# A graph network's edge loop: when the counts, the dense product and the self rows are done

## The chip, the cores and the metric

One core of a Trainium2 chip runs the kernel. The metric is device time in microseconds, the median of several executions; lower is better. The kernel before takes 2227.5 us (three runs, 2227.31 to 2227.76).

## What is computed

There are N = 6250 nodes with 128 features and E = 206,250 directed edges, sorted by target, each with a vector of 128 attributes. Cut to what matters (`src` and `dst` are the two ends of each edge):

```
# layer 0
msg  = relu(x[src] + edge_attr @ We.T + be)
aggr = segment_sum(msg, dst, N)
h    = (1 + eps) * x + aggr
h    = relu(batchnorm(h @ W1.T + b1)) @ W2.T + b2
x    = layernorm(x + relu(layernorm(h) * ln_g + ln_b + x))
# layer 1
x    = layernorm(x + segment_sum(x[src] @ W, dst, N) + x @ W_self)
```

## The kernel before, in words

**Edges.** The edges are taken in 202 groups of 1024, one per step g. For each group, GpSimd gathers the rows of the sources (`group(g)`, eight indirect DMAs at L683) into one of three buffers `xg`, and it may overwrite a buffer once the segment sum of the group three before is done. TensorE transposes the attributes (L1404), multiplies them by `We` (L1414, `project`), DVE adds the gathered rows (L1134), ScalarE applies relu (L772) and TensorE sums the messages into a window of 40 nodes with a one-hot matrix (L1425, `segments`). DVE adds that window to `acc` (L1121, `sums`), whose columns are nodes.

**Nodes.** Once the edges of a chunk of up to 4 x 128 nodes are done, the chunk passes through 18 stages (`stage`), each on one engine; they are spread over the three positions of the steps that follow, one or two per position. The last stages split the new features into three bf16 parts (`parts_r`), and write "self rows", `x + x @ W_self`, to the DRAM tensor `self_rows` (L580).

**Counts and dense product.** Layer 1 has no second pass over the edges. While the edges of layer 0 run, the kernel counts how many edges lead from each node to each node. A count group covers 32 target nodes against all sources, and there are 196. For each, DVE builds two one-hot matrices (L1152, L1154, `one_hots`), TensorE multiplies them in four parts of four matmuls (L1462, `count`) into `psC`, ScalarE copies them out (L791), and the counts go to DRAM. Their pace is `CRATE` groups per step from step 7. The aggregate of layer 1 is then (features x counts), a dense product in blocks: one block is 128 source nodes against a slab of 512 targets, three matmuls (L1526, `dense`), one per bf16 part. A piece is the counts of one (slab, chunk) pair, loaded by SP into one of four buffers (`load_piece`, L570); a run is up to three pieces of one slab that accumulate in one PSUM bank. When a run ends, DVE adds the bank to `acc` (L1166, L1168, `run_add`), in the step behind the one in which it ended.

**What sets the order.** `Plan` writes the order at build time. `counts_at` deals the count groups to steps, `nodes_at` the stages, and `dense_at` fills `blocks[g]`: it goes through the steps, gives each a number of blocks (`budget`: 7, 5 or 3 in a step with 0, 1 or 2 count groups, 4 after the last edge), and takes the slab with most ready chunks for the next run. A run that ends in step g lets the next begin in step g + 1, since all use bank `psD`. Each engine then runs its own fixed list of each step. TensorE: counts, transposes, stages, a third of the blocks, `project`, a third, `project`, a third, `segments`. DVE: `sums(g-1)`, `adds(g)`, stages, `run_add`, the one-hot matrices of the next step. SP: attributes of group g + 2, then pieces, then self rows to store. Every wait holds up what stands behind it on its engine.

**The end.** After the last edge step come the steps that hold only dense blocks (the drain), then `verdict()`, a check of the index ranges, and then the slabs: for each of 13, the final dense blocks (in the rotation `psD`, `psC`, `psC`, `psT`), `run_add`, eight products with `Wm` (L1607), `rows_in` (L1310), which adds the self rows that SP loaded (`load_slab`, four buffers in the attribute buffers `ea`, refilled behind each `store_slab`), squares on ScalarE, and on DVE the scaling (L1325), then the store to `out`. The final blocks of each slab are those of the last chunk, which is one tile of 128 nodes.

## Time and profile before

| | |
|---|---|
| median of three runs | 2227.5 us |
| the profiled execution's own time | 2223.57 us |
| its span, first to last instruction | 2221.7 us |
| mean granted TensorE clock | 0.919 |
| TensorE matmul busy | 1842.4 us |
| GpSimd busy | 1561.5 us |
| DVE busy | 1190.1 us |
| ScalarE busy | 909.9 us |

How to read it: busy times do not add up to the span, since engines work beside each other. The granted clock is a share of full speed: TensorE runs at one of two levels, 2.4 and 1.2 GHz, and 0.919 is the mean over the execution. Idle time of an engine matters only where another waits for it; "issue" before an instruction is time in which its engine waited for nothing that the profile shows.

### The profile page before, as it was taken

What the parts mean: (1) busy time and instruction counts of PE and PEld (TensorE: products, weight loads), DVE (VectorE), ACT (ScalarE), POOL (GpSimd) and SP (SyncE); (2) the same over time, 40 slices, a digit from 0 to 9 for tenths busy, and PEclk for the clock granted to TensorE, in tenths of its full rate; (3) what the DMA queues carried; (4) which work ended last, traced back from release to release, by engine and by line L of the source; (5) the groups of instructions that cost most, each with busy time, mean ns of one, the idle gap of its engine ahead of it and who ended that gap; (6) DMA issues with size and microseconds to landing.
All of it is one profiled execution on the core that took longest, in us unless ns stands there. A gap on an engine that the chain in (4) does not pass through costs nothing. (4 is left out here: it accounts for less than half of the span.)

```text
span 2221.7 us, 37400 instructions
## 1 busy us (share of the span) xinstructions
PE 1842.4 (83%) x13947; PEld 1515.2 (68%) x13947; DVE 1190.1 (54%) x1841; ACT 909.9 (41%) x1881; POOL 1561.5 (70%) x1642
## 2 busy tenths in 40 slices
PE   5587877887877888887798899898899998788685
PEld 4577767767776767777687677777677766666543
DVE  6565655755655655655665655665665622312425
ACT  2254444544544445444444444454444422222203
POOL 6777777777777777777777777777777777766300
PEclk9788888898898999998999999999999999899898
DMA  7555555555465556565566667566586765566356
GB/s 218 169 155 158 163 159 168 168 159 182 145 185 186 172 169 216 176 189 160 162 210 198 190 195 242 188 208 215 172 236 216 225 181 156 155 172 178 98 126 159
DMA packets 356442, 398.70 MB, mean 179 GB/s; under 512 B 126142, under 2 KB 290490, under 8 KB 355618
## 3 DMA queue, kind: packets, MB, share of 16 engines
q1 hardware_dynamic: 287586, 208.46, 31.8%
q0 software_dynamic: 52544, 108.57, 18.1%
q10 hardware_dynamic: 16128, 79.21, 9.3%
q8 instruction: 116, 1.90, 0.4%
q14 instruction: 68, 0.56, 0.1%
HBM read 306.54 MB, written 89.55 MB: 178 GB/s over the span
## 5 line engine op out<-in xcount | busy, mean ns | idle before, releaser
L683 POOL DMA_INDIRECT xg<-x_plus_be,src_all x1568 | 1494.5, 953 | 506.4 <-issue 470.5
L791 ACT CAST cb_r<-psC 128x392 f16<-128x392 f32 x784 | 370.1, 488 | 576.5 <-PE psC L1462 560.2
L1414 PE MATMUL psM<-WeT,eaT 128*128 128x128 f32 x3232 | 489.6, 301 | 113.5 <-DVE xg L1134 111.6
L1414 PEld LDWEIGHTS psM<-WeT,eaT 128*128 128x128 f32 x3232 | 455.1, 215 | 144.6 <-issue 130.5
L1526 PE MATMUL psD<-pn,parts_r 128*128 128x512 f16 (+1 forms) x1884 | 468.7, 388 | 74.4 <-DVE acc L1168 63.4
L1462 PE MATMUL psC<-lr 128*128 128x196 f16 x3136 | 399.2, 258 | 22.0 <-DVE lr L1154 22.0
L767 ACT COPY eaT<-psT 128x512 f32<-128x512 f32 x404 | 235.7, 583 | 440.4 <-PE psT L1404 439.2
L1425 PEld LDWEIGHTS psT<-hot,xg 128*128 128x128 f32 x3232 | 388.9, 194 | 15.2 <-issue 3.8
L1134 DVE TENSOR_TENSOR xg<-psM,xg 128x512 f32<-128x512 f32 x404 | 259.3, 683 | 235.6 <-DMA xg<-x_plus_be,src_all 235.4
L1425 PE MATMUL psT<-hot,xg 128*128 128x40 f32 x3232 | 385.5, 280 | 0.0
L1404 PE MATMUL psT<-ident,ea 128*128 128x128 f32 x1616 | 274.1, 296 | 125.3 <-DVE acc L1121 72.3
L1121 DVE TENSOR_TENSOR acc<-acc,psT 128x40 f32 x202 | 39.3, 195 | 615.7 <-PE psT L1425 609.4
L1526 PEld LDWEIGHTS psD<-pn,parts_r 128*128 128x128 bf16 x1884 | 180.8, 102 | 248.0 <-DVE acc L1168 78.5
L1154 DVE TENSOR_TENSOR lr<-psI,keyd 128x3136 f16<-128x3136 f16 x196 | 348.6, 1778 | 0.0
L1404 PEld LDWEIGHTS psT<-ident,ea 128*128 128x128 f32 x1616 | 192.6, 150 | 208.6 <-issue 130.6
L1462 PEld LDWEIGHTS psC<-lr 128*128 128x128 f16 x3136 | 302.7, 107 | 34.1 <-DVE lr L1154 23.1
L772 ACT ACTIVATE xg<-xg 128x512 f32<-128x512 f32 x404 | 257.0, 636 | 137.9 <-DVE xg L1134 137.6
L1152 DVE TENSOR_TENSOR lr<-psI,keyd 128x2048 f16<-128x2048 f16 x196 | 238.6, 1217 | 50.6 <-PE psC L1462 43.0
L977 DVE TENSOR_TENSOR hot<-dst_all,psI 128x320 f32<-128x320 f32 x201 | 95.9, 477 | 0.1
L683 POOL DMA_INDIRECT xg<-in_x,src_all x48 | 51.6, 1076 | 15.0 <-issue 14.2
L1168 DVE TENSOR_TENSOR acc<-acc,psD 128x512 f32<-128x512 f32 (+1 forms) x60 | 38.6, 644 | 40.2 <-PE psD L1526 40.2
L891 ACT ACTIVATE win<-lr 128x128 f16<-128x128 f32 (+1 forms) x49 | 14.5, 297 | 64.7 <-DVE lr L1310 64.7
(157 smaller groups left out, 555.5 us busy)
## 6 DMA issues: line engine op xcount, KB each, us to landing
ea<-in_edge_attr SPq DMA_DIRECT2D x202, 512.0 KB
counts<-cb_r ACTq DMA_DIRECT2D x98, 784.0 KB
pn<-counts SPq DMA_DIRECT2D x132, 512.0 KB
xg<-x_plus_be,src_all POOLq DMA_INDIRECT x1568
pn<-counts SPq DMA_DIRECT2D x12, 384.0 KB
pn<-counts SPq DMA_DIRECT2D x35, 128.0 KB
pn<-in_x SPq DMA_DIRECT2D x2, 1536.0 KB, 15.2
x_plus_be<-pn SPq DMA_DIRECT2D x2, 1536.0 KB
```

The costliest lines, as they stand in the source:

```text
L683: pool.indirect_dma_start(rows_[:, j, :], None, table, bass.IndirectOffsetOnAxis(ap=index[:, j:j + 1], axis=0)).then_inc(signal, 16)
L767: nc.scalar.copy(eaT[h][:, :, :], psT[:, :].rearrange("p (j e) -> p j e", j=JH)).then_inc(s_eaT, 1)
L772: nc.scalar.activation(m, m, ACT.Relu).then_inc(s_msg, 1)
L791: nc.scalar.copy(to, psC[q % 2][:, 0:2 * KEYS].rearrange("p (b t d) -> p b t d", b=2, d=BD)).then_inc(c_ev, 1)
L1134: nc.vector.tensor_add(m, psM[h][:, :].rearrange("p (j d) -> p j d", j=JH), m).then_inc(s_pre, 1)
L1152: nc.vector.tensor_tensor(Lh[b].rearrange("p t (c u) -> p t c u", u=DUPW), table(tab_l, P), spread(0, P), ALU.is_equal)
L1154: nc.vector.tensor_tensor(Rh[b].rearrange("p t (c u) -> p t c u", u=DUPW), table(tab_r, KEYS), spread(1, KEYS), ALU.is_equal).then_inc(c_h ...
L1404: ins = nc.tensor.transpose(psT[:, j * P:(j + 1) * P], ea_sb[b][:, h * JH + j, :], ident[:, :])
L1414: ins = nc.tensor.matmul(psM[h][:, j * D:(j + 1) * D], eaT[h][:, j, :], WeT[:, :], start=True, stop=True)
L1425: ins = nc.tensor.matmul(psA[:, 0:W], xg[g % XB][:, j, :], hot[g % 2][:, j, :], start=j == 0, stop=j == J - 1)
L1462: ins = nc.tensor.matmul(psC[q % 2][:, i * KEYS:(i + 1) * KEYS], Lh[b][:, m, :], Rh[b][:, m, :], start=t == 0, stop=t == TW - 1)
L1526: ins = nc.tensor.matmul(bank_of[r][:, 0:m * PD].rearrange("p (g f) -> p g f", f=PD), a, pc[:, :, k, :], start=st_, stop=sp_)
```

## The change

Four things are changed. Count groups go at 1.6 per step rather than 1.2. The budget of dense blocks is worked out from a time of TensorE: a step has 9.6 us, 5.7 of which the group of edges takes, 1.7 each count group, 0.6 each stage of TensorE, and a block takes 0.66; a rest of up to 2.0 is carried over. From two steps behind the last count group, runs rotate over the three banks `psD`, `psC[0]` and `psC[1]`, and a bank is free for a run if its last run did not end in the same step. Self rows get a place of their own for each of the 13 slabs (six in `lr`, six in `cb_r`, where the counts' buffers were, and one in the attribute buffer), and eleven are loaded in SP's list of the last eleven edge steps. And the last two chunks, one tile of 128 and one of 106 nodes, are one piece of two blocks per slab, in the finals.

```diff
-CRATE = 1.2
+CRATE = 1.6
+LAST = 2
+PE_STEP = 9.6
+PE_GROUP = 5.7
+PE_COUNT = 1.7
+PE_BLOCK = 0.66
+PE_NODE = 0.6
+BANKS = 3
...
     def budget(self, g):
+        nodes = sum(k in (0, 2, 4, 14, 16) for p in range(POS) for c, k in self.due.get((g, p), []))
         if g >= self.G:
-            return 4
-        n = len(self.cgs[g])
-        return (7, 5, 3)[n]
+            return PE_STEP - PE_GROUP
+        return PE_STEP - PE_GROUP - PE_COUNT * len(self.cgs[g]) - PE_NODE * nodes
+
+    def banks(self, g):
+        return 1 if g < self.cg_step[-1] + 2 else BANKS
...
-        g = spare = 0
-        self.first_run = {}
-        last_c = self.C - 1
-        while any(c != last_c for s, c in left) or cur:
+        g, spare = 0, 0.0
+        last_c = self.C - LAST
+        self.bank = []
+        ended = [-1] * BANKS
+        turn = 0
+        while any(c < last_c for s, c in left) or cur:
             room = self.budget(g) + spare
-            spare = 0
-            while room > 0:
+            while room >= PE_BLOCK:
                 if not cur:
-                    if self.blocks.get(g):
-                        spare = min(room, 3)
+                    n = self.banks(g)
+                    if ended[turn % n] >= g:
                         break
...
                     if not best:
                         break
+                    self.bank.append(turn % n)
                     cur = self.start(slab, best, left)
                 self.blocks.setdefault(g, []).append(cur.pop(0))
-                room -= 1
+                if not cur:
+                    ended[turn % n] = g
+                    turn = (turn + 1) % n
+                room -= PE_BLOCK
+            spare = min(room, 2.0)
             g += 1
         self.final = {}
         self.tail = max(g, self.last_node + 1, self.G)
+        self.chunks.append((self.chunks[last_c][0], sum(n for t, n in self.chunks[last_c:])))
         for s in range(self.SL):
-            cs = sorted(c for t, c in left if t == s)
+            left -= {(s, c) for c in range(last_c, self.C)}
             self.final[s] = len(self.runs)
-            self.blocks["final", s] = self.start(s, cs, left)
+            self.blocks["final", s] = self.start(s, [self.C], left)
...
-        YR = 4
-        ys = [ea_sb[k // 2][:, (k % 2) * 4:(k % 2) * 4 + 4, :] for k in range(YR)]
+        EARLY = 11
+        ys = [lr[:, (4 + k) * 512:(5 + k) * 512] for k in range(6)] + [cb_r[:, k * 512:(k + 1) * 512] for k in range(6)]
+        ys = [y.rearrange("p (t d) -> p t d", d=D) for y in ys] + [ea_sb[0][:, 0:4, :]]
...
-        tail_banks = [psD, psC[0], psC[1], psT]
+        run_banks = [psD, psC[0], psC[1]]
+        tail_banks = run_banks + [psT]
...
-            k_ = (r_ - plan.final[0]) % 4 if r_ >= plan.final[0] else 0
+            k_ = (r_ - plan.final[0]) % 4 if r_ >= plan.final[0] else plan.bank[r_]
...
+            def load_slab(k, s):
+                sp.wait_ge(S["st"], 16 * (k * C + chunk_of_slab[s] + 1))
+                sp.dma_start(ys[s][0:slab_blocks(s)[1], 0:slab_blocks(s)[0], :],
+                             slab_rows(y_dram, s)).then_inc(t_y[max(0, s - EARLY + 1)], 16)
...
                 for c in y_at.get(g, []):
                     store_y(c)
-            def load_slab(k, s):
-                if s >= YR:
-                    sp.wait_ge(T["z"], k * SL + s - YR + 1)
...
+                if G - EARLY <= g < G:
+                    if g == G - EARLY:
+                        sp.wait_ge(c_ev, 4 * CG)
+                        for b in range(2):
+                            sp.wait_ge(c_st[b], 16 * len(range(b, PAIRS, 2)))
+                    load_slab(0, g - G + EARLY)
...
-                for s in range(min(YR, SL)):
+                for s in range(0 if k else EARLY, SL):
                     load_slab(k, s)
...
                         store_slab(k, s - 2)
-                        if s - 2 + YR < SL:
-                            load_slab(k, s - 2 + YR)
...
-                dve.wait_ge(t_y[s % YR], k * loads_of(s, YR) + ring(s, YR))
+                if s < EARLY:
+                    dve.wait_ge(t_y[0], 16 * EARLY * (k + 1))
+                else:
+                    dve.wait_ge(t_y[s - EARLY + 1], 16 * (k + 1))
...
-                    if r == plan.final[0]:
+                    if bank_of[r] is not psD:
+                        pe.wait_ge(c_ev, 4 * CG)
+                    if bank_of[r] is psT:
                         pe.wait_ge(s_acc, G)
-                        pe.wait_ge(c_ev, 4 * CG)
-                    pe.wait_ge(S["p2"], max(plan.runs[r][1]) + 1)
+                    pe.wait_ge(S["p2"], min(max(plan.runs[r][1]) + 1, C))
```

## Rows read from the trace of the kernel before

**Rows 1.** The page's first part: busy us (share of the span) xinstructions of each engine.

```profile
PE 1842.4 (83%) x13947; PEld 1515.2 (68%) x13947; DVE 1190.1 (54%) x1841; ACT 909.9 (41%) x1881; POOL 1561.5 (70%) x1642
```

**Rows 2.** Groups of instructions: count | busy us, mean ns of one | idle before, releaser.

```profile
L683 POOL DMA_INDIRECT xg<-x_plus_be,src_all x1568 | 1494.5, 953 | 506.4 <-issue 470.5 <-PE psT L1425 35.8
...
L1154 DVE TENSOR_TENSOR lr<-psI,keyd 128x3136 f16<-128x3136 f16 x196 | 348.6, 1778 | 0.0
...
L1134 DVE TENSOR_TENSOR xg<-psM,xg 128x512 f32<-128x512 f32 x404 | 259.3, 683 | 235.6 <-DMA xg<-x_plus_be,src_all 235.4
...
L1152 DVE TENSOR_TENSOR lr<-psI,keyd 128x2048 f16<-128x2048 f16 x196 | 238.6, 1217 | 50.6 <-PE psC L1462 43.0 <-ACT keyd L780 7.5
...
L1497 PE MATMUL psN<-Ws_sb,pn 128*128 128x128 f32 (+1 forms) x98 | 14.5, 291 | 1.4 <-ACT pn L824 1.4
...
L1210 DVE TENSOR_TENSOR pn<-pn,rows 128x512 f32<-128x512 f32 (+3 forms) x14 | 8.8, 630 | 0.5
```

**Rows 3.** Windows: stretch, its us, busy (xinstructions) per engine, PEclk, DMA share, GB/s.

```profile
60.60:1089.00 1028.40, 829.95 (x6432) 731.76 (x6432) 602.05 (x855) 480.16 (x957) 779.62 (x816) 0.90 0.55 170
...
1370.00:1776.00 406.00, 371.92 (x2918) 302.66 (x2918) 241.46 (x346) 188.45 (x382) 304.14 (x320) 0.97 0.68 209
1776.00:2067.00 291.00, 252.14 (x1645) 185.58 (x1645) 72.88 (x165) 66.49 (x123) 210.56 (x221) 0.91 0.57 167
2067.00:2116.00 49.00, 32.02 (x211) 26.03 (x210) 25.43 (x80) 11.36 (x26) 15.22 (x16) 0.78 0.32 90
...
2137.00:2174.00 37.00, 30.05 (x132) 12.18 (x132) 6.09 (x10) 0.00 (x0) 0.00 (x0) 1.00 0.62 138
2174.00:2189.00 15.00, 11.90 (x76) 7.97 (x77) 10.41 (x26) 5.40 (x35) 0.00 (x0) 1.00 0.82 172
```

**Rows 4.** Waits of the whole span: who waited for whom, us in total, times, longest.

```profile
POOL xg L683 <- PE psT L1425: 35.8, 26, 6.8
...
PE psD L1526 <- DVE acc L1168: 63.4, 49, 6.6
```

**Rows 5.** Windows of two steps with dense blocks only, and of a two-count step.

```profile
1880.50:1896.30 15.80, 13.33 (x116) 12.66 (x116) 4.24 (x10) 4.46 (x8) 11.93 (x13) 0.89 0.52 153
...
1425.60:1434.60 9.00, 8.88 (x77) 7.80 (x77) 5.45 (x9) 5.26 (x12) 6.87 (x8) 1.00 0.54 176
```

**Rows 6.** Timeline of GpSimd: start us, us, engine, line; the last gather.

```profile
2093.11 0.95 POOL L683 DMA_INDIRECT xg<-x_plus_be,src_all  x1 [0.31 <-issue]
```

**Rows 7.** Timeline of step 198 [idle before, releaser].

```profile
2073.26 3.98 PE L1526 MATMUL psD<-pn,parts_r 128*128 128x512 f16 x9 [5.08 <-DVE acc L1168]
...
2078.96 0.18 DVE L1231 RECIPROCAL st<-st 128x3 f32<-128x3 f32 x1 [4.69 <-ACT st L818]
```

**Rows 8.** Timeline of the drain and the slabs.

```profile
2115.67 0.20 DVE L1121 TENSOR_TENSOR acc<-acc,psT 128x40 f32 x1 [4.01 <-PE psT L1425]
...
2137.24 5.35 PE L1526 MATMUL psD<-pn,parts_r 128*128 128x512 f16 x24 [0.78 <-DVE acc L1168]
...
2176.21 0.38 PE L1592 MATMUL psN<-ident,fcol 128*1 128x128 f32 x2
...
2178.21 0.82 PE L1526 MATMUL psD<-pn,parts_r 106*128 106x512 f16 x3 [1.40 <-DVE acc L1168]
...
2184.93 1.05 PE L1607 MATMUL psM<-Wm_sb,acc 128*128 128x128 f32 x8
...
2194.89 0.69 DVE L1310 TENSOR_TENSOR lr<-psM,ea 128x512 f32<-128x512 f32 x1 [0.50 <-issue]
...
2196.38 0.68 DVE L1168 TENSOR_TENSOR acc<-acc,psD 128x512 f32<-128x512 f32 x1
...
2208.88 0.69 DVE L1310 TENSOR_TENSOR lr<-psM,ea 128x512 f32<-128x512 f32 x1 [1.62 <-DMA ea<-self_rows]
...
2211.56 0.29 DVE L1310 TENSOR_TENSOR lr<-psM,ea 106x128 f32<-106x128 f32 x1 [1.11 <-DMA ea<-self_rows]
```

More of the change, by code:

```diff
@@ L398, in program @@
         T = {n: sem(f"t_{n}") for n in ["w", "z", "sq", "v", "sd", "rs", "o"]}
-        t_y = [sem(f"t_y{b}") for b in range(YR)]
+        t_y = [sem(f"t_y{b}") for b in range(3)]
         t_out = [sem(f"t_out{b}") for b in range(ZR)]
@@ L466, in program @@
                         for plane in (1, 0) for a in range(0, BT, 4)]
-        chunk_of_slab = [max(c for c, (t, n) in enumerate(plan.chunks) if t * P < min(N, (s + 1) * SLAB))
+        chunk_of_slab = [max(c for c, (t, n) in enumerate(plan.chunks[:C]) if t * P < min(N, (s + 1) * SLAB))
                          for s in range(SL)]
@@ L606, in _ @@
                     store_y(c)
-            def load_slab(k, s):
-                if s >= YR:
-                    sp.wait_ge(T["z"], k * SL + s - YR + 1)
-                sp.wait_ge(S["st"], 16 * (k * C + chunk_of_slab[s] + 1))
-                sp.dma_start(ys[s % YR][0:slab_blocks(s)[1], 0:slab_blocks(s)[0], :],
-                             slab_rows(y_dram, s)).then_inc(t_y[s % YR], 16)
+                if G - EARLY <= g < G:
[4 more added lines that the diff above has]
+                    load_slab(0, g - G + EARLY)
             def store_slab(k, s):
@@ L1311, in rows_in @@
                                      psM[s % 2][0:r, 0:n_ * D].rearrange("p (t d) -> p t d", d=D),
-                                     ys[s % YR][0:r, 0:n_, :]).then_inc(T["z"], 1)
+                                     ys[s][0:r, 0:n_, :]).then_inc(T["z"], 1)
             def variance(k, s):
```

## The prediction

> **What bounds the kernel now.** I read the page first [rows 1]: TensorE is busy 83% of the span and GpSimd 70%. Neither share says what sets the time, so the groups of instructions come next [rows 2]. One gather takes GpSimd 953 ns, and 470.5 us of its idle time, 0.30 us before each of 1568 gathers, are "issue", in which it waits for nobody. Eight gathers make a group, one group per step: 8 x (0.953 + 0.30) = 10.0 us. That is a clock for the whole loop, if nobody holds it up. The windows show whether somebody does [rows 3]. From 60.6 to 1089 us GpSimd issues 816 gathers in 1028.4 us, 1.260 us each, 10.08 us per group. From 1370 to 1776 it is 320 in 406 us, 10.15 per group; from 1776 to 2067 it is 221 in 291 us, 10.53 per group. So the first half runs at the gathers' pace and the end of the loop does not. The waits say who is in the way [rows 4]: GpSimd waits 35.8 us for TensorE's segment matmul (it wants its `xg` buffer back), 26 times; at 0.3 us of ordinary issue time each, 8 us of these are no wait, so 28 us are lost. And TensorE itself waits 63.4 us before dense matmuls for the addition that empties `psD`, the only bank dense runs use inside the loop.
>
> Where TensorE is late is seen in the last steps. In step 198 [rows 7] its dense matmuls stand 5.08 us behind DVE's `run_add`, which is queued on DVE behind a node stage; ACT and the reciprocal of the next stage (4.69 us) then wait in turn behind TensorE. The last gather is issued by 2094.06 [rows 6] and the last segment sum ends at 2115.87 [rows 8], 21.8 us behind it. From there three pieces follow: the drain of dense blocks (to the start of the first final block at 2178.21: 62.3 us), the thirteen slabs (first final block to the last `rows_in` at 2211.56: 33.4 us), and the last squares, scaling and stores (10.1 us to the end of the span, 2221.7).
>
> **Which work moves.** Running the two planners by hand gives integers and no times. Counts: 196 groups, finished in step 170 before, in step 129 after. Dense blocks (three matmuls each): before 98 in steps 40 to 103, 101 in 104 to 129, then 4.1 per step to 170, 6.2 per step from 171 to 201 in lumps of 10 and 2, and 69 in the drain; after 78, 42, then 5.5 per step, even, from 131 to 201, and 92 in the drain. Tiles 47 and 48 become one piece of two blocks per slab, so the finals hold 26 blocks rather than 13. Total blocks are unchanged (637).
>
> **Counts at 1.6, steps 7 to 129.** Nothing is added, 1.6 counts rather than 1.2 stand in a step. DVE: the two one-hot builds are 1217 + 1778 ns, 3.0 us a count [rows 2]; a step of two counts gives 6.0, two additions of 0.68 [rows 2] and some 0.7 of short work, 8.1 us, one of one count 5.1. TensorE: the step of 1425.6 to 1434.6 us [rows 5] holds 77 matmuls, the 40 of the edge work, 28 of counts and 9 dense ones, and takes 9.0 us. A mean step is then about 0.6 x 9.0 + 0.4 x 7 = 8.2 us; node stages, per chunk of 16.5 steps some 11 us of DVE (13 operations like L1210's 0.63 us, the rest short), make it 8.9, and the clock of 0.90 [rows 3] about 9.3 at most. That is under 10.08: the gathers hide it, as they hide today's. Bounds: 0 us if so; if the chain count -> one-hot -> segment sum bound instead, 10.5 us a step or more, 123 x 0.4 = 50 us lost. I take 0, being nearest to the row of a real two-count step, and 2 us of stalls where a node stage falls into such a step (three `xg` buffers let TensorE fall some 20 us behind the gathers; it stands at about 10).
>
> **Dense by TensorE's time, three banks.** Steps 181 and 182 of before, 1880.5 to 1896.3 [rows 5], hold 116 matmuls = 2 x 40 + 36 dense in 15.8 us: 7.9 us a step at 6 blocks, no counts, clock 0.89, and with one bank wait still in it. After step 131 every step is like that: 7.9, plus node stages (five per chunk like L1497's, 14.5 / 14 = 1.04 us [rows 2], or less: 4 us, 0.3 a step) and their waits, under 9. Under 10.08 again, so the 28 us of GpSimd's waits go, save about 2. What is late next is the gather itself, and nothing under it can be had. The bank wait goes because the bank wanted was closed three runs earlier. Bound from the other side: 10.53, today's pace of that stretch, which would leave all 28 us in place.
> The end of the loop: gathers end at 2094.06 - 28 + 2 + 2 = 2070. Behind them the chain was 21.8 us; the 5.08 us that step 198 loses to one bank goes [rows 7], leaving 16.7; its checks, a string of DVE work, and the doubled node stages stay. Segment sums end at 2086.7 rather than 2115.9: 29.2 us earlier. Bounds for this term: 36 (no leftover stall, a chain of 14) and 12 (the stalls halved, chain unchanged).
>
> **Drain.** Before, 69 blocks, worth 68.2 full ones since slab 12 is narrow; a full block is 5.35 / 8 = 0.669 us [rows 8]. 68.2 x 0.669 = 45.6 of the 60.3 us up to the verdict's matmul at 2176.21 [rows 8]; the rest is bank waits of 0.78 us per run (14 of them, 10.9 us [rows 8]) and 3.8 of slow clock and node matmuls at its start. After: 92 blocks worth 83.3, 55.7 us, plus the same 3.8, no bank waits: 59.5. Gain 0.8 us. What three banks give is spent on the 23 blocks that the planner leaves for the drain. A piece of four blocks (512 KB) is then eaten every 2.68 us, 196 GB/s; the stretches of [rows 3] show 138 GB/s at a DMA share of 0.62 in this very drain and 209 at 0.68 inside the loop, so it should be fed. If only the 172 GB/s of 2174 to 2189 came, a piece would take 3.05 us, 21 x 0.37 = 8 us more. I take 0.
>
> **Self rows in 13 places.** Eleven loads move from the slab loop to SP's queue of steps 191 to 201; each issue is about 0.5 us there, behind the attribute load of its step and ahead of the next step's, which is wanted a step later: hidden, and their waits (counts stored, chunk 10 stored) were met long before. In the slab loop DVE waited for these loads, 1.62 us before slab 11's addition [rows 8], and a slab took (2211.56 - 2194.89) / 6 = 2.78 us. DVE's own work is 2.17 (2194.89 to the end of the addition at 2197.06). Without the loads TensorE is late next: with two blocks per final, 6 x 0.223 + 1.05 for eight products [rows 8] = 2.40 us a slab, and the first slabs lose the lead that single blocks gave them. 12 x 2.40 + 1.7 = 30.5 against 33.4: 2.9 us. Bounds: 5.5 (DVE's 2.17 decides) and -2 (both engines alternate).
>
> **A page against the row.** In the drain before, with one bank, the granted clock is 1.00, that is 2.4 GHz, and in the first slabs, on four banks, 1.00 too [rows 3]; inside the dense stretch of the loop it is 0.91. The Trainium skill (TensorE: Matmul & The Clock Gate, "A second HAM failure mode: psum-queue depth-cycling") warns that cycling through PSUM banks can make the clock oscillate. By it three banks would cost what they save; by the row of four banks they would cost nothing. The row is of this kernel, so it decides, and what is left of the rule is the second rival.
>
> **The sum.** 29.2 + 0.8 + 2.9 = 32.9 us. The profiled execution took 2223.57 for a span of 2221.7; it becomes 2190.7. The median of the runs, 2227.5, is 3.9 above it: 2194.6. I forecast 2194.
>
> **Rivals.**
> (1) The end of the loop stays late. For: step 198's length is partly the DVE chain of stages and checks, which the change leaves alone. Against: both long waits in it hang on the dense bank. Then term one is 14, not 29: 2209. Chance 0.17.
> (2) TensorE binds from step 131 on, by its clock (the slower side). 7.9 us at 0.89 is 7.0 at full clock and 14.1 at 1.2 GHz; with 0.5 for stages and waits. It decides once the mean step passes 10.08, a mean clock under 0.74, and the kernel is slower than before once it passes about 10.5, near 0.70. At the lowest clock of [rows 3], 0.78 over 2067 to 2116, it would be 9.5 and hidden; for a price I suppose 0.66, as far again below: 11.1 us, 71 x 1.0 = 71 us lost, 2265. For: the clock falls after waits, and there will be a wait for the gather in each step. Against: 0.90 in the first half with longer waits. Chance 0.03.
> (3) Counts at 1.6 bind steps 7 to 129. For: in a two-count step a one-hot build cannot start before the last count of the step before it, and the segment sum stands behind it on DVE. Against: the 9.0 us step of [rows 5], with nine dense matmuls in it. At 10.5 us: 2194 + 50 = 2244, slower; at 10.25, 2215, still faster. Chance 0.06, half of it each.
> (4) The drain is fed too slowly: 2202, by the 8 us above. Chance 0.12.
> (5) The loads were no limit and two-block finals cost: slabs at 2.9, 12 x 0.5 = 6 us: 2200. Chance 0.1.
>
> **How the numbers follow.** The forecast as it stands has 0.5, its own range 2184 to 2203. With (1), (4) and (5) the range is 2180 to 2216; that leaves out the high ends of (2) and (3) and some of the low side. A measurement of this kernel tells 0.2%, 4.5 us, from no change. Faster 0.93, same 0.01, slower 0.06, from (2), (3) and a little for what I have not seen.
>
> **What would show it.** Windows: gathers at 10.1 us per group in every stretch to the end of the loop; GpSimd's wait for the segment matmul under 10 us; dense waits for DVE's additions under 10 us in the whole run. Last segment sum at about 2087. Drain of 60 us with no DMA as releaser. In the slabs no wait for `self_rows`, 2.4 us each, TensorE's products as releaser. It is wrong if GpSimd's time per group rises above 10.2 before step 130 (counts) or after it (clock or stages), or if the drain is longer than 65 us.

## The result, and the profile after

The changed kernel takes 2190.35 us (median of four runs, 2187.83 to 2192.89) beside 2227.4 us for the kernel before in the same runs: a ratio of 0.9837, 95% interval 0.982 to 0.9854. The forecast was 2194. The profiled execution took 2188.39 us for a span of 2186.7.

The span before and after, cut at the same events (us from the start of the span; all from the two traces):

| | before | after | step to the next, before / after |
|---|---|---|---|
| last gather ends | 2094.1 | 2060.2 | 21.8 / 21.8 |
| last segment sum ends (DVE) | 2115.9 | 2082.0 | 60.3 / 61.9 |
| verdict's matmul | 2176.2 | 2143.9 | 2.0 / 2.4 |
| first final block | 2178.2 | 2146.3 | 33.4 / 30.1 |
| last `rows_in` | 2211.6 | 2176.4 | 10.2 / 10.3 |
| end | 2221.7 | 2186.7 | |

So 35.0 us went: 33.9 up to the last gather, nothing on balance in the chain behind it (which hides a gain and a loss of about 4 us, see below), -2.0 (a loss) up to the first final block, 3.2 in the slabs, -0.1 behind them.

The page, beside [rows 1 and 2]: busy time and instructions of each engine, then the chain of work that ended last, then groups of instructions (count | busy us, mean ns | idle us before them and what ended it).

```profile
PE 1810.9 (83%) x13947; PEld 1514.6 (69%) x13947; DVE 1189.3 (54%) x1831; ACT 896.9 (41%) x1881; POOL 1556.7 (71%) x1642
...
POOL 58%; issue 20%; PE 14%; DMA 4%; DVE 3%; ACT 0%; SPq 0%; DVEq 0%; POOLq 0%
...
L706 POOL DMA_INDIRECT xg<-x_plus_be,src_all x1568 | 1490.0, 950 | 477.9 <-issue 471.2
...
L1553 PE MATMUL psC<-pn,parts_r 128*128 128x512 f16 (+2 forms) x1005 | 243.1, 382 | 2.5 <-DMA pn<-counts 2.5
L1553 PE MATMUL psD<-pn,parts_r 128*128 128x512 f16 (+2 forms) x888 | 221.5, 380 | 27.6 <-DVE acc L1191 17.9
```

The chain is now 58% gathers and 20% "issue", mostly the 0.30 us between two gathers. The gather's idle time is 477.9 us, of which 471.2 is that issue time: 6.7 us are left for TensorE, where there were 35.8 [rows 4]. The dense matmuls are split over `psC` and `psD`, and those into `psC` never wait for an addition.

The waits (time, times, longest), beside [rows 4]:

```profile
PE psD L1553 <- DVE acc L1191: 17.9, 4, 7.8
PE psD L1553 <- DVE acc L1189: 9.7, 4, 5.3
POOL xg L706 <- PE psT L1451: 6.7, 22, 0.3
```

Before, TensorE waited 63.4 us for the bank behind one of the two additions of `run_add` and 9.9 behind the other, 73.3 in all; now it is 17.9 and 9.7, together 27.6. All of it is into `psD`: 25.8 us before 1370 us, where one bank is still in use, none from there to the end of the drain, and 1.8 before the first final block. GpSimd's longest wait for the segment matmul is 0.3 us, the ordinary issue time.

The windows, beside [rows 3] (stretch, its length, PE, PEld, DVE, ACT, GpSimd busy us and instructions, granted clock, DMA share, GB/s):

```profile
60.60:1089.00 1028.40, 845.80 (x7024) 762.31 (x7025) 713.27 (x933) 545.98 (x1129) 779.08 (x819) 0.91 0.59 183
1370.00:1776.00 406.00, 355.31 (x2389) 269.44 (x2389) 120.15 (x266) 102.95 (x188) 307.56 (x323) 0.98 0.63 184
1776.00:2067.00 291.00, 241.01 (x1612) 190.69 (x1612) 85.62 (x205) 68.31 (x128) 215.28 (x227) 0.91 0.58 169
2100.00:2140.00 40.00, 37.54 (x192) 17.66 (x190) 5.08 (x8) 0.00 (x0) 0.00 (x0) 0.96 0.68 175
```

First row: 819 gathers where 816 stood, with a third more counts in each step, so the counts stay hidden. Second: 323 gathers in 406 us, 1.257 us each, where 320 stood. Third: 227 where 221 stood, though the last 7 us of this stretch now lie behind the last gather. The fourth row is a piece of the drain.

Step 198 in the timeline (start, us, engine, line, operation, count, [idle before <- releaser]), beside [rows 7]:

```profile
2034.19 1.29 DVE L1157 TENSOR_TENSOR xg<-psM,xg 128x512 f32<-128x512 f32 x2 [4.36 <-DMA xg<-x_plus_be,src_all]
...
2039.52 0.52 ACT L838 ACTIVATE pn<-pn 128x384 f32<-128x384 f32 x1 [8.29 <-DVE pn L1246]
2039.94 0.61 ACT L795 ACTIVATE xg<-xg 128x512 f32<-128x512 f32 x1
...
2041.08 1.16 PE L1440 MATMUL psM<-WeT,eaT 128*128 128x128 f32 x8 [1.96 <-ACT eaT L790]
...
2042.37 1.83 DVE L1101 TENSOR_REDUCE viol<-dst_all 128x1 f32<-128x1616 f32 x1
...
2044.48 3.47 PE L1451 MATMUL psT<-hot,xg 128*128 128x40 f32 x16
...
2046.24 2.55 DVE L1110 MEMSET thr<- 1x184 f32 x13
...
2049.68 0.18 DVE L1144 TENSOR_TENSOR acc<-acc,psT 128x40 f32 x1
2050.01 1.09 PE L1430 MATMUL psT<-ident,ea 128*128 128x128 f32 x4 [2.05 <-DVE acc L1144]
...
2059.22 0.95 POOL L706 DMA_INDIRECT xg<-x_plus_be,src_all  x1 [0.30 <-issue]
...
2081.80 0.20 DVE L1144 TENSOR_TENSOR acc<-acc,psT 128x40 f32 x1 [3.67 <-PE psT L1451]
```

The 5.08 us for a dense bank is gone. What is left, from the adds of step 198 at 2034.19 to the next step's transposes at 2050.01, is some 16 us, where a gather group needs 10. Two chains run side by side in it. On DVE, the adds, a node stage, the checks from L1101 on, whose MEMSETs end near 2049, and then the segment sum stand in one list. On ScalarE, the relu of this step's messages (L795, 0.61 us of work) is queued behind a node stage that waits 8.29 us for DVE's stage; the segment matmuls stand behind that relu, run slowly (3.47 us for 16) and end at 2047.95, 1.7 us before the sum.

Whether step 198 is shorter than before is best read from its adds to its segment sum, since the adds themselves wait 4.36 us for the gathered rows, which is the pace of the loop and no loss. Before, that is 2067.32 to 2087.2, 19.8 us; after, 2034.19 to 2049.9, 15.7 us. The three steps behind it, up to the last segment sum, went the other way, from 28.7 to 32.1 us. The windows of both parts, before and then after (columns as above):

```profile
2067.30:2087.20 19.90, 11.46 (x64) 7.45 (x64) 13.89 (x45) 3.35 (x7) 9.88 (x11) 0.83 0.29 89
2087.20:2115.90 28.70, 20.39 (x146) 18.58 (x146) 11.34 (x35) 8.01 (x19) 5.33 (x6) 0.74 0.34 90
...
2034.20:2049.90 15.70, 10.70 (x44) 7.70 (x44) 13.84 (x44) 2.65 (x6) 11.74 (x14) 0.65 0.48 140
2049.90:2082.00 32.10, 26.20 (x149) 19.73 (x150) 11.42 (x35) 8.01 (x19) 8.13 (x8) 0.82 0.36 96
```

In step 198 DVE has the same work, 13.9 and 13.8 us, and now fills 88% of the step with it. In steps 199 to 201 TensorE is busy 5.8 us more: the plan gives them 13 full dense blocks, where the plan before gave 12 of which 11 were of the narrow slab 12, worth 3.3 full ones.

### The profile page after: what moved, and what is told of

It is laid out like the page before. It is cut to its first block, busy times and chain, and to the rows that moved or that the text cites. A ratio compares the mean times of both kernels' runs of the same rounds, so it can differ in the third digit from the quotient of the medians.

```text
span 2186.7 us, 37374 instructions
## 1 busy us (share of the span) xinstructions
PE 1810.9 (83%) x13947; PEld 1514.6 (69%) x13947; DVE 1189.3 (54%) x1831; ACT 896.9 (41%) x1881; POOL 1556.7 (71%) x1642
## 4 chain that ended last, share of the span: by engine, by line
POOL 58%; issue 20%; PE 14%; DMA 4%; DVE 3%; ACT 0%; SPq 0%; DVEq 0%; POOLq 0%
POOL xg L706 57%; DMA xg<-x_plus_be,src_all 4%; PE psM L1440 3%; PE psC L1553 3%; PE psD L1553 3%; PE psT L1451 2%; PE psC L1488 1%; PE psT L1430 1%; DVE xg L1157 1%; POOL lr L738 1%; DVE parts_r L1034 1%; DMA ea<-in_edge_attr 1%; PE psM L1634 0%; DMA out_rows<-lr 0%; DVE lr L1177 0%
## 5 line engine op out<-in xcount | busy, mean ns | idle before, releaser
L706 POOL DMA_INDIRECT xg<-x_plus_be,src_all x1568 | 1490.0, 950 | 477.9 <-issue 471.2
L1440 PEld LDWEIGHTS psM<-WeT,eaT 128*128 128x128 f32 x3232 | 450.0, 213 | 170.9 <-issue 152.4
L814 ACT CAST cb_r<-psC 128x392 f16<-128x392 f32 x784 | 354.1, 490 | 323.9 <-PE psC L1488 313.8
L790 ACT COPY eaT<-psT 128x512 f32<-128x512 f32 x404 | 235.1, 582 | 605.8 <-PE psT L1430 598.0
L1488 PE MATMUL psC<-lr 128*128 128x196 f16 x3136 | 364.5, 255 | 13.3 <-DVE lr L1177 13.3
L795 ACT ACTIVATE xg<-xg 128x512 f32<-128x512 f32 x404 | 256.6, 635 | 192.0 <-DVE xg L1157 184.0
L1488 PEld LDWEIGHTS psC<-lr 128*128 128x128 f16 x3136 | 293.4, 104 | 21.7 <-DVE lr L1177 14.0
L1175 DVE TENSOR_TENSOR lr<-psI,keyd 128x2048 f16<-128x2048 f16 x196 | 239.3, 1221 | 71.1 <-PE psC L1488 63.4
L1553 PE MATMUL psC<-pn,parts_r 128*128 128x512 f16 (+2 forms) x1005 | 243.1, 382 | 2.5 <-DMA pn<-counts 2.5
L1553 PE MATMUL psD<-pn,parts_r 128*128 128x512 f16 (+2 forms) x888 | 221.5, 380 | 27.6 <-DVE acc L1191 17.9
L1553 PEld LDWEIGHTS psC<-pn,parts_r 128*128 128x128 bf16 (+1 forms) x1005 | 100.8, 102 | 89.1 <-issue 13.6
L1553 PEld LDWEIGHTS psD<-pn,parts_r 128*128 128x128 bf16 (+1 forms) x888 | 85.5, 101 | 89.7 <-DVE acc L1191 18.8
## 6 DMA issues: line engine op xcount, KB each, us to landing
pn<-in_x SPq DMA_DIRECT2D x2, 1536.0 KB, 13.4
```

Of the source, the lines that this page charges most:

```text
L706: pool.indirect_dma_start(rows_[:, j, :], None, table, bass.IndirectOffsetOnAxis(ap=index[:, j:j + 1], axis=0)).then_inc(signal, 16)
L790: nc.scalar.copy(eaT[h][:, :, :], psT[:, :].rearrange("p (j e) -> p j e", j=JH)).then_inc(s_eaT, 1)
L795: nc.scalar.activation(m, m, ACT.Relu).then_inc(s_msg, 1)
L814: nc.scalar.copy(to, psC[q % 2][:, 0:2 * KEYS].rearrange("p (b t d) -> p b t d", b=2, d=BD)).then_inc(c_ev, 1)
L1175: nc.vector.tensor_tensor(Lh[b].rearrange("p t (c u) -> p t c u", u=DUPW), table(tab_l, P), spread(0, P), ALU.is_equal)
L1440: ins = nc.tensor.matmul(psM[h][:, j * D:(j + 1) * D], eaT[h][:, j, :], WeT[:, :], start=True, stop=True)
```

## The experiments

All runs are judged by their ratio to the kernel before, run beside them; the after kernel stands at 0.9837. Runs of one kernel spread over 5 us (2187.83 to 2192.89 above) and in three of the kernels below nearly 8, and the intervals of the ratios are 3 to 7 us to either side, so I read no difference under some 4 us between two medians. Smaller differences are read within the traces, from one event to the next.

### Each part alone, or left out

**rate12**: the counts back at their old pace, all else as changed.

```diff
-CRATE = 1.6
+CRATE = 1.2
```

> The changed kernel with counts at 1.2 per step again (the last in step 170), all else kept. The plan then leaves 177 blocks to the drain, 85 more than with 1.6. Theory (the counts' pace sets how early dense blocks may start, and each block that the loop can't take is paid in the drain): the loop still ends at the gathers' pace, last segment sum near 2082, and 85 x 0.669 = 57 us more in the drain: about 2247, slower than before. Rival (the three banks bring the gain, the pace is neutral): within 5 us of 2190.

Measured: 2226.24 us, ratio 1.0004 (0.9988 to 1.0019). All of the gain is gone, but not in the loop: the gathers end at 2061.3, as in the after kernel (2060.2). The even budget keeps the loop at the gathers' pace by itself. One bank is in use up to step 172 here, and TensorE waits 54.3 and 26.3 us for it, 80.6 in all, more than in the kernel before; GpSimd waits 7.9 us for TensorE all the same. The time is in the drain, 98.9 us rather than 61.9, TensorE busy all along:

```profile
POOL xg L706 <- PE psT L1451: 7.9, 18, 1.9
...
2080.00:2180.00 100.00, 97.38 (x547) 48.56 (x546) 15.62 (x41) 2.50 (x9) 0.00 (x0) 0.97 0.68 180
```

177 blocks are left for it, since counts end in step 170 and the even budget can't place in 30 steps what it could in 70. Those of slab 12 are narrow, so the 177 are worth 139.7 full ones; 56.4 more than after, by 0.669 us, is 37.7 us, and 37.1 came. I had the mechanism and too many full blocks in it, hence 2247.

**rate16only**: the kernel before with counts at 1.6 and nothing else.

```diff
-CRATE = 1.2
+CRATE = 1.6
```

> The kernel before with counts at 1.6 per step and nothing else: one bank, budgets of 7, 5, 3 blocks, self rows and finals as before. The plan then leaves 134 blocks for steps 171 to 201 rather than 191, and 54 to the drain rather than 69. Theory (the room that earlier counts make is most of the gain, the rest is the banks and the slabs): GpSimd's wait for the segment matmul falls from 36 to about 10 us, the drain is 15 x 0.669 = 10 us shorter: about 2200. Rival (without three banks the dense blocks still hold up the loop): last segment sum at 2110 or later, 2215 or more.

Measured: 2221.03 us, 0.9977 (0.9963 to 0.9991). The two waits that stood in the kernel before are both larger than there (63.4 and 35.8, [rows 4]):

```profile
PE psD L1526 <- DVE acc L1168: 72.3, 55, 6.0
POOL xg L683 <- PE psT L1425: 44.0, 26, 7.7
```

The last segment sum comes at 2126.8, 11 us later than before, 8.7 of them behind the last gather, and the drain is 13.5 us shorter (46.8 for 60.3). It is what the rival said, 2215 or more with a segment sum behind 2110. Earlier counts alone let the old budget put more blocks into steps that one bank then holds up.

**bank1**: the after kernel, with one bank for all runs of the loop and the drain.

```diff
-BANKS = 3
+BANKS = 1
```

> The changed kernel with all runs of the loop and the drain in one bank. The plan leaves 100 blocks to the drain, 8 more. Theory (a bank's wait is hidden in the loop, where the gathers leave about 1 us per step, and paid in the drain): last segment sum within 5 us of 2082, drain longer by 8 x 0.669 = 5.4 and about 20 waits of 0.78 = 16 us: about 2212. Rival A (banks bring nothing that isn't hidden): 2196. Rival B (the waits also break the gathers' pace): GpSimd waits over 15 us for the segment matmul, 2225 or more.

Measured: 2220.94 us, 0.9974 (0.9962 to 0.9986). The bank waits are 96.7 us, and three places lose: the last gather comes 18.1 us later, the chain behind it is 5.4 longer, so that the last segment sum ends at 2105.6 (+23.6), and the drain takes 74.3 (+12.4, of which 8 more blocks are 5.4). From the adds of step 198 to its sum it is 19.0 us, where three banks had 15.7. That is rival B in kind, GpSimd's waits above 15 us, if not quite its 2225.

```profile
PE psD L1553 <- DVE acc L1191: 73.0, 39, 8.6
PE psD L1553 <- DVE acc L1189: 23.7, 11, 6.1
POOL xg L706 <- PE psT L1451: 20.2, 18, 4.4
...
1370.00:1776.00 406.00, 358.36 (x2305) 264.36 (x2304) 110.62 (x253) 96.84 (x178) 302.32 (x317) 0.92 0.61 178
1776.00:2067.00 291.00, 246.10 (x1636) 189.83 (x1634) 80.28 (x183) 69.61 (x130) 216.90 (x228) 0.89 0.58 168
```

With one bank the clock is 0.92 and 0.89 in the stretches where three banks had 0.98 and 0.91 (and the kernel before, on one bank with counts among its work, 0.97 and 0.91 [rows 3]): the rival by which turning over banks costs clock finds nothing here either.

**selfring**: self rows through four places again, each refilled in the slab loop.

```diff
-        ys = [y.rearrange("p (t d) -> p t d", d=D) for y in ys] + [ea_sb[0][:, 0:4, :]]
+        YR = 4
+        ys = [ea_sb[k // 2][:, (k % 2) * 4:(k % 2) * 4 + 4, :] for k in range(YR)]
...
-                    load_slab(0, g - G + EARLY)
...
+                        if s - 2 + YR < SL:
+                            load_slab(k, s - 2 + YR)
```

> The changed kernel with the self rows loaded as before, in a ring of four buffers behind each store. Theory (the ring's load, not an engine, set the pace of a slab): slabs take 2.75 us again rather than 2.19, 10 x 0.56 = 5.6 us more: 2196, with self_rows as DVE's releaser. Rival (two-block finals would have kept TensorE as the limit at 2.2 us anyway): within 2 us of the changed kernel.

Measured: 2196.22 us, 0.986 (0.9832 to 0.9888). By its interval the ratio alone doesn't tell it from the after kernel; the trace does, with slabs of 36.7 us rather than 30.1. DVE waits for the loads in front of seven additions:

```profile
DVE lr L1330 <- DMA ea<-self_rows: 7.2, 7, 1.9
...
2163.44 0.69 DVE L1330 TENSOR_TENSOR lr<-psM,ea 128x512 f32<-128x512 f32 x1 [1.00 <-DMA ea<-self_rows]
```

So the early loads are worth some 6 us, as the theory said and twice the 2.9 in my sum, because two blocks per final, alone, would have made the slabs longer than before (36.7 against 33.4).

**last1**: only the last chunk is kept for the finals, as before, so 13 more blocks have to be done ahead of them.

```diff
-LAST = 2
+LAST = 1
```

> The changed kernel with the last chunk alone in the finals (13 blocks there, as in the kernel before) and the one ahead of it in the drain: 105 blocks there, worth 95.5 full ones rather than 83.3. Theory (two-block finals are free since a slab lasts 2.2 us on DVE as well): slabs stay at 2.2 us, the drain grows by 12.2 x 0.669 = 8.2 us: 2198. Rival (two-block finals made TensorE the limit of the slabs): slabs at 1.7 to 1.9 us, 4 to 6 us won back there: 2193.

Measured: 2199.69 us, 0.9884 (0.9861 to 0.9907). The drain is 74.1 us, 12.2 more, for blocks worth 12.2 full ones more, which are 8.2 us at 0.669. Of the other 4 us, 3.5 are waits for a piece of the counts, 5.95 us in four waits in this drain, where after has one of 2.46:

```profile
PE psC L1553 <- DMA pn<-counts: 4.0, 4, 2.4
PE psD L1553 <- DMA pn<-counts: 2.1, 1, 2.1
```

(The fourth wait of the first line, 0.2 us, lies in the slabs.) The slabs are 28.4 us (-1.8), most of them 2.1 apart, which is the theory again. Beside a slab that DVE bounds, a second block on TensorE costs next to nothing; in the drain, where TensorE is alone on the path, it costs in full.

### The chain behind the last gather

**latechecks**: DVE's checks (the work from L1101 on, seen above at 2042 to 2049) moved from step 198 to step 207, in the drain.

```diff
-                if g == G - 4:
+                if g == G + 5:
```

> The changed kernel with the range checks (two reductions and sixteen small operations on DVE, 7.3 us) moved from step 198 into the drain, step 207, where DVE idles. Theory (step 198 lasts 20 us because ScalarE's relu stands behind a node stage that waits for DVE's 4.5 us stage; the checks end only 1.7 us behind the segment matmul): last segment sum 2 us earlier, 2188. Rival (the checks are the chain): 7 us earlier, 2183.

Measured: 2192.08 us, 0.9841 (0.9815 to 0.9867): no gain. From the adds to the sum step 198 is 14.3 us rather than 15.7, near the 2 us of the theory, and the three steps behind it are 34.7 rather than 32.1. Without 7.3 us of DVE's work the step is 1.3 us shorter: ScalarE's chain ends that close behind.

**ticks1**: node stages one per position to the end, not two in the last steps.

```diff
-        return 2 if g >= self.G - 4 else 1
+        return 1
```

> The changed kernel with one node stage per position in the last four edge steps too, where it has two. The stages of the last two chunks then run to step 212, in the drain, which still ends at step 218 with blocks worth 81.3 full ones, not 83.3. Theory (the second stage in a position makes ScalarE's relu wait for DVE's long stage): step 198 falls from 20 to about 13 us, the last segment sum stands 14 to 16 us behind the last gather rather than 21.8: 2182 to 2185. Rival (the chain behind the last gather is the edge work itself and the slow clock): 2189 to 2190.

Measured: 2176.86 us, 0.9776 (0.9749 to 0.9804), 13.5 us faster than the after kernel. The segment sums end 13.4 us behind the last gather rather than 21.8. But not for the reason given: step 198, from adds to sum, is still 14.5 us. Steps 199 to 201 take 11.5, 8.95 and 4.66 us (after: 11.6, 11.2, 9.3) with 14 full blocks in them, one more than after. TensorE is busy in 24.6 of their 25.2 us, where after it was 26.2 of 32.1: with the stages of the last chunks spread into the drain it hardly waits for them. The drain is 58.1 (-3.7), its last stretch to the first final block 0.5 (after: 2.4).

**relufirst**: ScalarE's relu of the first half ahead of the node stage of position 0, in all steps.

```diff
+                if g < G:
+                    relu(g, 0)
                 for c, k in plan.due.get((g, 0), []):
                     stage(0, c, k)
...
-                if g < G:
-                    relu(g, 0)
```

> The changed kernel with ScalarE's first relu of a step put ahead of the node stage of the first position. Theory (in step 198 the relu stands 8.3 us behind a stage that waits for DVE, and TensorE's segment matmul behind the relu): step 198 falls from 20 to about 15 us, the last segment sum to 16 to 18 us behind the last gather rather than 21.8: 2185. Rival (DVE's own list, stage and checks, makes the step long whatever ScalarE does): step 198 at 19 us or more, 2189 or more.

Measured: 2192.59 us, 0.9859 (0.9829 to 0.9889): no gain, as the rival had it. The relu did come earlier, at 2036.3 rather than 2039.9, and the path went round it:

```profile
2035.59 1.29 DVE L1157 TENSOR_TENSOR xg<-psM,xg 128x512 f32<-128x512 f32 x2 [5.85 <-DMA xg<-x_plus_be,src_all]
2036.31 0.63 ACT L795 ACTIVATE xg<-xg 128x512 f32<-128x512 f32 x1 [5.18 <-DVE xg L1157]
...
2041.52 0.57 ACT L790 COPY eaT<-psT 128x512 f32<-128x512 f32 x1
...
2045.75 1.87 PE L1451 MATMUL psT<-hot,xg 128*128 128x40 f32 x16
...
2050.99 0.18 DVE L1144 TENSOR_TENSOR acc<-acc,psT 128x40 f32 x1
```

Now the copy of the next attributes (L790) is the one behind the stage, and TensorE's `project` waits for it. From the adds to the sum it is 15.6 us, as against 15.7.

### More blocks in the loop

**step106**: the planner's budget per step 1 us larger, since TensorE's steps had room.

```diff
-PE_STEP = 9.6
+PE_STEP = 10.6
```

> The changed kernel with PE_STEP = 10.6 rather than 9.6: 7 blocks a step rather than 6, and 25 blocks (22.6 full ones) left for the drain rather than 92 (83.3). Theory (a step of 6 blocks takes 8.92 us against a gather's pace of 10.04, so one block more is free, and each block taken into the loop saves its 0.669 us in the drain): drain 41 us shorter, the loop's end up to 10 us later, for steps with node stages now pass the pace: 2150 to 2165. Rival (the disturbed steps need that slack): GpSimd waits over 30 us for the segment matmul, 2180 or more.

Measured: 2155.2 us, 0.9685 (0.9662 to 0.9708), 35 us faster than the after kernel and the fastest of this study. The theory held. The drain is 16.6 us (25 blocks, worth 22.6, in place of 92), and the loop pays less for it than it saves: the gathers end 4.1 us later, the chain behind them is 29.4 (+7.6).

```profile
1370.00:1520.00 150.00, 142.48 (x955) 104.90 (x954) 42.77 (x97) 36.90 (x68) 113.53 (x120) 1.00 0.70 202
...
POOL xg L706 <- PE psT L1451: 7.6, 15, 1.9
```

TensorE is busy 95% of that window, at full clock, and GpSimd still issues 120 gathers in 150 us, 1.25 us each. Between steps 133 and 162 the median step with seven blocks takes 9.57 us here and with eight 10.22. The planner now runs dry: in steps 163 to 172 and 181 to 188 it finds no ready block to fill them with. By its plan the blocks went mostly somewhere else than where I had seen room: steps 40 to 130, beside the counts, take 204 rather than 124, and steps 131 to 201, with the dry ones, 382 rather than 395.

**step106_ticks1** (both edits), **step106_ticks1_relu** (and `relu` first), **both_chains** (and the checks in step 207, and both relus and attribute copies ahead of the position-0 stage in the steps behind the last count):

> PE_STEP = 10.6 and one node stage per position in the last steps together. Theory (the two gains are of different places, the room in the steps and the chain of the last four steps): last segment sum about 8 us earlier than with 10.6 alone, the drain 28.6 full blocks rather than 22.6, 4 us longer: 2148 to 2152. Rival (with so short a drain the stages of the last two chunks, now in steps 201 to 212, are its limit): drain over 25 us, 2156 or more.

Measured: 2156.92 us, 0.9689 (0.9659 to 0.9718).

> The same with the first relu ahead of the node stage as well. Theory: 2 to 4 us earlier than without it, since 7-block steps leave little room to make up for a step with a stage: 2146 to 2149. Rival: no difference.

Measured: 2156.53 us, 0.9695 (0.9666 to 0.9725).

> PE_STEP = 10.6 and one stage per position, with both chains of step 198 taken off: the range checks run in the drain, and in the steps behind the last count ScalarE does both relus and both attribute copies ahead of its node stage. Theory (each of the two alone changed nothing, since the other is as long: ScalarE's copy and relu stand behind the 4.5 us stage of DVE, and DVE's sums stand behind 7.3 us of checks): step 198 falls from 19 to 12 us or less, the last segment sum comes 5 to 8 us earlier than with 10.6 and one stage per position alone: 2148 to 2152. Rival (the step is long by TensorE's own work at the slow clock): step 198 at 17 us or more, 2155 to 2157.

Measured: 2155.88 us, 0.9689 (0.9671 to 0.9708). None is faster than step106 alone, as the three rivals said of the time. The chain behind the last gather shrinks as meant, from 29.4 us to 18.1, 15.4 and 13.1, and the drain grows, from 16.6 to 29.7, 29.7 and 35.3; these three plans leave it 31 blocks rather than 25, 6 of them 4 us. In both_chains TensorE, in the drain, waits 11.1 us for one node stage, since the stages, taken one at a time, now come later than the dense blocks can cover:

```profile
PE psN L1522 <- DVE pn L1261: 11.1, 1, 11.1
...
2046.24 1.46 PE L1557 MATMUL psC<-pn,parts_r 128*128 128x512 f16 x3 [3.79 <-DVE acc L1195]
```

Step 198, from adds to sum, is 17.5 us in step106, which puts 7 blocks into it rather than 5, 18.0 in the next two and 16.4 in both_chains: there the wait is again for a dense bank, behind DVE's stage.

## Why the prediction was nearly right, and the step that failed

**The loop to the last gather** (forecast 2070, measured 2060.2). The mechanism held: gathers set the pace, and where TensorE was held up it held up GpSimd. The term was mis-sized. I took 28 us out and added 4 of stalls; what came was 33.9. GpSimd's waits for the segment matmul gave 29.1 (35.8 to 6.7), the stalls I had set aside did not appear, the first gather came 1.0 us earlier, the gathers themselves took 4.5 less (a mean of 953 to 950 ns, 1568 times), and the issue times 0.7 more. The 4.5 and the 1.0 are no gain of the change: over the traces of this study the mean lies between 949.7 and 953.1 ns and the first gather between 88 and 94 us, and selfring, whose edge loop is that of the after kernel, has 953.0. So some 5 us of the 33.9 are luck. Bank waits alone are not the cause either. With one bank (bank1) GpSimd's waits are 20.2 us, so at most 13.5 of the 29.1 hang on the banks; rate12 has 80.6 us of bank waits and GpSimd's waits stay at 7.9. The rest I put down to the even budget, against the lumps of 10 and 2 blocks; that is argued, as no run had the old budget with three banks.

**The chain behind it** (forecast 16.7, measured 21.8). This is the step that failed, and not at the wait I took out. "The 5.08 us that step 198 loses to one bank goes, leaving 16.7" came nearly true for step 198: from adds to sum it fell by 4.2 us, and bank1, with one bank, has 3.3 of them back. What failed is that I left steps 199 to 201 as they were. They took 3.4 us more (28.7 to 32.1), and step 198 began 0.8 us later against the last gather, so the chain came out as long as before. The plan that I had worked out puts 13 full blocks into those three steps for 3.3, and behind the last gather nothing hides them. Over the runs that keep two stages per position, these steps take 28.7 us with 3.3 full blocks (before), 32.1 with 13 (after), 33.8 with 14 (bank1), 37.1 with 17 (step106) and 37.0 with 18 (rate16only), on the whole some 0.6 us a block; the other runs with 13 have 32.1 to 33.1, and latechecks 34.7. That ties most of the loss to the blocks, though no run changed those blocks alone. It was a move and not only a loss, as the drain had them to do otherwise. It is not rival (1), whose term was 14 us and whose segment sum would have come near 2102. But rival (1) was right that DVE's stages and checks bound step 198 next. The experiments took the candidates in what is left of it out one at a time: of 15.7 us the checks are worth 1.3 (latechecks), the double stages 1.2 (ticks1), the first relu 0.1. No single one is the cause, since another chain ends within 2 us of it. The segment sums ended at 2082.0 against 2086.7: an error of 10 us in the loop and one of 5 in the chain that partly cancel.

**Counts at 1.6** (forecast hidden, 2 us of stalls): 819 gathers in the first window, none lost. Rival (3) did not come. rate12 and rate16only add what I had not said: the pace of the counts is worth 36 us with the other parts and 6 alone, because it only makes room, and the other parts are what uses it.

**The drain** (forecast 59.5, measured 61.9 to the verdict's matmul). The bank waits went as said. A piece of the counts was late once:

```profile
2104.59 14.41 PE L1553 MATMUL psC<-pn,parts_r 128*128 128x512 f16 x66
...
2123.30 10.91 PE L1553 MATMUL psC<-pn,parts_r 128*128 128x512 f16 x42 [2.46 <-DMA pn<-counts]
...
2143.85 0.38 PE L1619 MATMUL psN<-ident,fcol 128*1 128x128 f32 x2
2146.28 1.47 PE L1553 MATMUL psD<-pn,parts_r 128*128 128x512 f16 x6 [1.83 <-DVE acc L1191]
```

66 matmuls in 14.41 us are 0.218 each, 0.655 a block. The 2.46 us at 2123.30 are all of rival (4), at less than a third of its 8 us. They are as long as what the forecast lacks, in part by chance: at 0.655 a block the 83.3 are 1.2 us shorter than I had them, and the start of the drain cost about 1 us more than its 3.8. The stretch ran at a DMA share of 0.68 and 175 GB/s, near the 172 that rival (4) took for its price, and TensorE stood still only this once; in last1, with 13 more blocks, it stood still four times, 5.95 us in all. The last stretch, from the verdict's matmul to the first final block, I had left at 2.0; it was 2.4.

**The slabs** (forecast 2.40 us each, 30.5; measured 2.19 and 30.1).

```profile
2156.34 1.46 PE L1553 MATMUL psC<-pn,parts_r 128*128 128x512 f16 x6
2156.54 0.69 DVE L1336 TENSOR_TENSOR lr<-psM,lr 128x512 f32<-128x512 f32 x1
2158.53 1.46 PE L1553 MATMUL psC<-pn,parts_r 128*128 128x512 f16 x6
2158.73 0.69 DVE L1336 TENSOR_TENSOR lr<-psM,lr 128x512 f32<-128x512 f32 x1
...
2170.33 0.69 DVE L1336 TENSOR_TENSOR lr<-psM,cb_r 128x512 f32<-128x512 f32 x1 [0.67 <-DMA out_rows<-lr]
...
2176.41 0.29 DVE L1336 TENSOR_TENSOR lr<-psM,ea 106x128 f32<-106x128 f32 x1 [0.49 <-DMA out_rows<-lr]
```

One `rows_in` to the next is 2158.73 - 2156.54 = 2.19 us, DVE's own time of 2.17 [rows 8], with TensorE equally back to back (2158.53 - 2156.34 = 2.19). I had added the start-to-end time of six matmuls to that of eight products; they overlap by some 0.2 us. The total agrees with the forecast by luck: twelve slabs were 26.4 us and not 28.8, and from the first final block to the first `rows_in` it was 3.7 and not 1.7. No wait for `self_rows` is left; three of the last slabs wait instead, 1.4 us in all, for the output store that frees their place. last1 gives about 2.09 a slab with half the blocks, so both engines' limits lie within 0.1 us of each other.

**The rivals on the clock.** Rival (2) asked for a mean below 0.74 after step 131; it was 0.98 and 0.91. What the row of four banks had said, that turning over banks costs no clock, held for three. By "A second HAM failure mode: psum-queue depth-cycling" of the Trainium skill (TensorE: Matmul & The Clock Gate) it should have swung between the two levels; the trace does not bear it out: a mean of 0.98 over 1370 to 1776 with three banks leaves some 4% of that time to the lower level, and one bank had 0.92 there (bank1) and 0.97 (before).

**What it named as signs.** Of the signs that were to show it, three did not come: bank waits under 10 us in the whole run (27.6, but 25.8 of them early, where they held nobody up), no DMA as releaser in the drain (2.46 us), and TensorE's products as what the slabs wait for (DVE is back to back).

**What I read and did not follow up.** The working had TensorE's step at 7.9 to 9 us under a gather pace of 10.08, "and nothing under it can be had". It was true of the loop and not of the whole: time of TensorE stood free in the steps while 92 blocks waited for the drain. step106 leaves 67 fewer to it, for 35 us. Its plan fills steps 40 to 130, beside the counts, and steps 131 to 162, and then has no block at all for 17 of the steps behind.

**What stays open.** Why step 198 still takes 15.7 us in full: the bank is out of it, two chains end within 2 us of each other (DVE's stages and checks, and ScalarE's queue with TensorE's `project` and segment matmuls), and the granted clock is 0.65 there; no run took the clock away from the waits. Nor did a run give back the blocks of steps 199 to 201, or try a planner that doesn't run dry, or stages that finish before the drain under the larger budget; the 16.6 us of drain in step106 and the 11.1 us wait in both_chains bound what is left there.

## What to carry to other kernels

Where one engine's queue sets the pace of a loop, count how much of the others' time lies unused below that pace and fill it with what now waits behind the loop; a schedule by counts of blocks hides that room, one in microseconds per step shows it. When a wait is booked as a gain, book the whole stretch around it: the wait in step 198 went nearly as forecast, and the work that the new plan put into the three steps behind it took as much back. A wait named in the trace is also only the last of those that end there: taking out one candidate of a step with two chains of like length gave 0.1 to 1.3 us. And parts of a change that make room and parts that use it can't be priced one by one: here one part was worth 6 us alone and 36 with the others.

## What the runs showed of the hardware

Turning over three PSUM banks did not lower TensorE's granted clock. Over 1370 to 1776 us it was 0.98 with three banks (TensorE busy 355 of 406 us), 0.92 with one (358) and 0.97 in the kernel before, on one bank with counts as well (372). In step106, on three banks, it was 1.00 over 1370 to 1520, with the engine busy 95%, and 0.92 over 1370 to 1776, which takes in the steps without dense blocks. In step 198, where TensorE is busy 10.7 of 15.7 us, it was 0.65 after; the 16 segment matmuls took 3.47 us there and 1.87 in relufirst. The indirect gather of 128 rows costs GpSimd a mean of 0.950 us and 0.30 to the next one, at 1.2 or 1.6 count groups a step (953 and 950 ns, within the spread of 949.7 to 953.1 over all traces) and with TensorE busy 88% or 95%; 28 to 42 of the 1568 take more than 1.1 us in every trace (1.27 and 1.28 us twice near 2052 in after), whatever the edit.
